# Spline routing: one-pass normalisation, four tiles at a time, counting by additions, ranks bank by bank

## The edit

ScalarE normalises the stream in one activation per tile, with scale and bias, where VectorE first subtracted the means. The loop over banks is written out: VectorE writes all normalised tiles into a buffer of their own (`x2`), from which they are also stored, so that GpSimd's copies fall away; TensorE turns four tiles into one PSUM bank, ScalarE signs the four in one instruction, and the index terms of a bank are added by one matmul. `chosen` is kept in the order of tiles. The scan over tiles becomes seven additions within chunks of eight tiles and sums over the chunks; TensorE adds the ranks chunk by chunk, with one more matmul per chunk, and VectorE multiplies and reduces each chunk as it comes. In the list stage, the product with the tile number moves to GpSimd.

```diff
-            less_index = sb("sp_less_index", [P, SPLINES + CLUSTERS], BF16)
+            less_index = sb("sp_less_index", [P, BANK_TILES, SPLINES + CLUSTERS], BF16)
...
-            chosen = sb("sp_chosen", [P, SPLINES, KEYS], BF16)
-            so_far = sb("sp_so_far", [P, SPLINES, KEYS], BF16)
-            after_first = sb("sp_after_first", [P, SPLINES, KEYS], BF16)
+            chosen = sb("sp_chosen", [P, KEYS, SPLINES], BF16)
+            CH = 8
+            CHUNKS = TILES // CH
+            so_far = sb("sp_so_far", [P, CHUNKS, CH, SPLINES], BF16)
+            ahead = sb("sp_ahead", [P, CHUNKS + 1, SPLINES], BF16)
...
-                    sp.wait_ge(s_copy, BANK_TILES + (n + 1) * CUT)
+                    sp.wait_ge(s_xs, (n + 1) * CUT)
                     sp.dma_start(xn_rows.rearrange("(t p) d -> p t d", p=P)[:, n * CUT:(n + 1) * CUT, :],
-                                 xn[:, n * CUT:(n + 1) * CUT, :]).then_inc(s_kept, 16)
+                                 x2[:, n * CUT:(n + 1) * CUT, :]).then_inc(s_kept, 16)
                 sp.wait_ge(s_kept, 48)
...
-                ch.mark(pool.memset(after_first[:], 1.0))
...
-                pool.iota(less_index[:, 0:SPLINES].rearrange("p (c l) -> p c l", c=CLUSTERS),
-                          pattern=[[0, CLUSTERS], [-1, PER_CLUSTER]], base=0, channel_multiplier=0,
+                pool.iota(less_index[:, :, 0:SPLINES].rearrange("p b (c l) -> p b c l", c=CLUSTERS),
+                          pattern=[[0, BANK_TILES], [0, CLUSTERS], [-1, PER_CLUSTER]], base=0, channel_multiplier=0,
                           allow_small_or_imprecise_dtypes=True).then_inc(s_const, 1)
...
-                def keep(i, n):
-                    for j in range(n):
-                        t = i * BANK_TILES + j
-                        pool.wait_ge(s_xs, t + 1)
-                        pool.tensor_copy(xn[:, t, :], xs[j][:]).then_inc(s_copy, 1)
-                bank_loop(pool, keep)
+                for n in range(3):
+                    pool.wait_ge(s_column, n + 1)
+                    if n >= 2:
+                        pool.wait_ge(s_list, n - 1)
+                    pool.tensor_tensor(holds[n % 2][:, :, 1, :], at_column[n % 2][:],
+                                       tile_no[:, n * CUT:(n + 1) * CUT, None].to_broadcast([P, CUT, COLUMNS]),
+                                       ALU.mult).then_inc(s_tile, 1)
...
-                dve.tensor_tensor(xn[:], resid[:], mean[:, :, None].to_broadcast([P, TILES, D]), ALU.subtract)\
-                    .then_inc(s_centred, 1)
+                dve.scalar_tensor_tensor(out=shift[:], in0=mean[:], scalar=-1.0, in1=rstd[:], op0=ALU.mult, op1=ALU.mult)\
+                    .then_inc(s_shift, 1)
...
-                def normalise(i, n):
-                    for j in range(n):
-                        t = i * BANK_TILES + j
-                        dve.wait_ge(s_xT_ps, t + 1)
-                        dve.wait_ge(s_copy, t + 1)
-                        dve.tensor_scalar(xs[j][:], xn[:, t, :], mean[:, ds(t, 1)], rstd[:, ds(t, 1)],
-                                          ALU.subtract, ALU.mult).then_inc(s_xs, 1)
-                bank_loop(dve, normalise)
+                for t in range(TILES):
+                    dve.tensor_scalar(x2[:, t, :], xn[:, t, :], mean[:, t:t + 1], rstd[:, t:t + 1],
+                                      ALU.subtract, ALU.mult).then_inc(s_xs, 1)
...
-                dve.tensor_tensor(chosen[:].rearrange("p s t -> p t s"), t_key[:],
-                                  t_max[:, :, None].to_broadcast([P, KEYS, SPLINES]), ALU.is_equal).then_inc(s_chosen, 1)
+                dve.tensor_tensor(chosen[:], t_key[:], t_max[:, :, None].to_broadcast([P, KEYS, SPLINES]),
+                                  ALU.is_equal).then_inc(s_chosen, 1)
 
                 dve.wait_ge(s_chosen, 1)
-                ch.step(dve.tensor_tensor_scan(so_far[:].rearrange("p s t -> p (s t)"),
-                                               after_first[:].rearrange("p s t -> p (s t)"),
-                                               chosen[:].rearrange("p s t -> p (s t)"), 0.0, ALU.mult, ALU.add))
+                by_chunk = chosen[:, 0:CHUNKS * CH, :].rearrange("p (c t) s -> p c t s", t=CH)
+                ch.mark(dve.tensor_copy(so_far[:, :, 0, :], by_chunk[:, :, 0, :]))
+                for t in range(1, CH):
+                    ch.sync()
+                    ch.mark(dve.tensor_tensor(so_far[:, :, t, :], so_far[:, :, t - 1, :], by_chunk[:, :, t, :], ALU.add))
+                ch.sync()
+                ch.mark(dve.tensor_copy(ahead[:, 1, :], so_far[:, 0, CH - 1, :]))
+                for c in range(2, CHUNKS + 1):
+                    ch.sync()
+                    ch.mark(dve.tensor_tensor(ahead[:, c, :], ahead[:, c - 1, :], so_far[:, c - 1, CH - 1, :], ALU.add))
+                ch.sync()
                 dve.sem_inc(s_before, 1)
...
-                                              chosen[:, :, c * CH:c * CH + n].rearrange("p s t -> p t s"), ALU.mult))
+                                              chosen[:, c * CH:c * CH + n, :], ALU.mult))
+                    ch.sync()
+                    ch.mark(dve.tensor_reduce(dest[:, c * CH:c * CH + n], rank[:, c * CH:c * CH + n, :], AX_X, ALU.add))
                 ch.sync()
-                ch.step(dve.tensor_reduce(dest[:], rank[:], AX_X, ALU.add))
                 ch.step(dve.tensor_copy(dest_i[:], dest[:]))
...
-                    ch.mark(dve.tensor_tensor(at_line[n % 2][:], line_no[:, None, :].to_broadcast([P, CUT, P]),
-                                              low[:, t:t + CUT, None].to_broadcast([P, CUT, P]), ALU.is_equal))
-                    dve.wait_ge(s_column, n + 1)
-                    ch.sync()
-                    dve.tensor_tensor(holds[n % 2][:, :, 1, :], at_column[n % 2][:],
-                                      tile_no[:, t:t + CUT, None].to_broadcast([P, CUT, COLUMNS]),
-                                      ALU.mult).then_inc(s_line, 1)
+                    dve.tensor_tensor(at_line[n % 2][:], line_no[:, None, :].to_broadcast([P, CUT, P]),
+                                      low[:, t:t + CUT, None].to_broadcast([P, CUT, P]), ALU.is_equal).then_inc(s_line, 1)
...
-                    nc.scalar.activation(xn[:, t, :], xn[:, t, :], ACT.Identity, scale=rstd[:, t:t + 1])\
-                        .then_inc(s_normed, 1)
+                    nc.scalar.activation(xn[:, t, :], resid[:, t, :], ACT.Identity, scale=rstd[:, t:t + 1],
+                                         bias=shift[:, t:t + 1]).then_inc(s_normed, 1)
...
-                def take_signs(i, n):
...
-                    act.wait_ge(s_score, (i + 1) * BANK_TILES + BANK_TILES)
+                def take_signs(b):
+                    act.wait_ge(s_xT_ps, b + 1)
+                    if b >= TRIO:
+                        act.wait_ge(s_score, b - TRIO + 1)
+                    n = len(BUNCHES[b]) * P
+                    nc.scalar.activation(signs[b % TRIO][:, 0:n], ps_x[b % TRIO][:, 0:n], ACT.Sign, bias=gb_cols[:, 1:2],
+                                         scale=gb_cols[:, 0:1]).then_inc(s_sign, 1)
+                def take_scores(i):
+                    act.wait_ge(s_score, bank_end(i))
                     scores = ps_r[:, i, 0:BANK_TILES * WIDTH].rearrange("p (t s) -> p t s", t=BANK_TILES)
-                    now = ds(i * BANK_TILES, BANK_TILES)
+                    now = slice(i * BANK_TILES, (i + 1) * BANK_TILES)
                     nc.scalar.copy(t_key[:, now, :], scores[:, :, 0:SPLINES]).then_inc(s_taken, 1)
                     nc.scalar.copy(c_key[:, now, :], scores[:, :, SPLINES:WIDTH]).then_inc(s_taken, 1)
 
-                bank_loop(act, take_signs)
+                taken = 0
+                for b in range(len(BUNCHES)):
+                    take_signs(b)
+                    if bank_end(taken) + 1 == b:
+                        take_scores(taken)
+                        taken += 1
+                for i in range(taken, BANKS):
+                    take_scores(i)
...
-                def turn_and_score(i, n):
...
-                bank_loop(pe, turn_and_score)
+                pe.wait_ge(s_const, 7)
+                def turn(b):
+                    pe.wait_ge(s_xs, BUNCHES[b][-1] + 1)
+                    if b >= TRIO:
+                        pe.wait_ge(s_sign, b - TRIO + 1)
+                    for j, t in enumerate(BUNCHES[b]):
+                        mm = nc.tensor.transpose(ps_x[b % TRIO][:, j * P:(j + 1) * P], x2[:, t, :], ident[:])
+                    mm.then_inc(s_xT_ps, 1)
+                def score(b):
+                    pe.wait_ge(s_sign, b + 1)
+                    for j, t in enumerate(BUNCHES[b]):
+                        i, k = t // BANK_TILES, t % BANK_TILES
+                        if k == 0:
+                            nc.tensor.matmul(ps_r[:, i, 0:BANK_TILES * WIDTH], ones[0:1, :],
```

(122 more changed lines are left out.)

## What the kernel has to compute

```python
    def _L1_ffn_ref(x, gamma, beta, Wd, spline_bases, spline_slopes, Wu, scale):
        NUM_TILES = 64
        TPC = 8
        GRID = 16
        EPS = 1e-05
        B, S, D = x.shape
        T, DH, _ = Wd.shape
        C = T // TPC
        N = B * S
        mu = x.mean(-1, keepdims=True)
        var = ((x - mu) ** 2).mean(-1, keepdims=True)
        xn = (x - mu) * jax.lax.rsqrt(var + EPS) * gamma + beta
        xf = xn.reshape(N, D)
        tile_sigs = jnp.sign(Wd.mean(axis=1))
        cluster_sigs = jnp.sign(tile_sigs.reshape(C, TPC, D).mean(1))
        in_sigs = jnp.sign(xf)
        best_c = jnp.argmax(in_sigs @ cluster_sigs.T, axis=-1)
        tile_scores = (in_sigs @ tile_sigs.T).reshape(N, C, TPC)
        sc = jnp.take_along_axis(tile_scores, best_c[:, None, None], axis=1)[:, 0, :]
        local_best = jnp.argmax(sc, axis=-1)
        tidx = best_c * TPC + local_best
        h = jnp.einsum('nd,nhd->nh', xf, Wd[tidx])
        hn = jax.nn.sigmoid(h)
        idx = jnp.clip((hn * GRID).astype(jnp.int32), 0, GRID - 1)
        base = jnp.take_along_axis(spline_bases[tidx], idx[..., None], axis=-1)[..., 0]
        slope = jnp.take_along_axis(spline_slopes[tidx], idx[..., None], axis=-1)[..., 0]
        local_pos = hn * GRID - idx.astype(h.dtype)
        hs = base + slope * local_pos
        y = jnp.einsum('nh,ndh->nd', hs, Wu[tidx]) * scale[tidx][:, None]
        return x + y.reshape(B, S, D)
...
    h = h + _L1_ffn_ref(_layernorm(h, axis=-1), L1_ffn_gamma, L1_ffn_beta, L1_ffn_Wd, L1_ffn_spline_bases, L1_ffn_spline_slopes, L1_ffn_Wu, L1_ffn_scale)
    return h
```

## The kernel as it stood

| | us |
|---|---|
| median of 3 runs (lowest, highest) | 1189.22 (1188.67, 1189.87) |
| the profiled execution: its time, its span | 1192.03, 1189.9 |
| routing stage in the trace | about 730 to 833 |
| second normalising, turning, signing and scoring | 757.07 to 783.21 |
| list of rows, from ranks to `to_row` | 819.7 to 833.3 |
| first product of 33 columns (L668), beside a GpSimd fill, and its second occurrence | 1.60, 0.18 |
| busy TensorE, VectorE, ScalarE, GpSimd over the span | 845.7, 704.3, 471.3, 612.0 |
| granted TensorE clock from 740 to 820 (share of full speed) | 0.50 |

### Profiler output for the unedited kernel

The page is one execution under the profiler, slowest core; times in us unless marked ns, Lnnn a source line. Parts: engine busy times, 40 slices in busy tenths (PEclk is TensorE's granted clock), DMA queues, the critical chain, the costliest instruction groups (busy, mean ns, idle before and its releaser), DMA issues. The chain is left out here.

```text
span 1189.9 us, 26717 instructions
## 1 busy us (share of the span) xinstructions
PE 845.7 (71%) x8367; PEld 664.9 (56%) x8367; DVE 704.3 (59%) x1599; ACT 471.3 (40%) x1032; POOL 612.0 (51%) x925
## 2 busy tenths in 40 slices
PE   5999999999865637999178893424367767776750
PEld 5777777777744526999155551211255555555540
DVE  1575565656545484666257785777266666566652
ACT  0333333333332223444033332520165666666651
POOL 2677677777763057775577741600414443444321
PEclk9999899999965557999668886555555555555555
DMA  7432333323202302345511100100488888888865
GB/s 258 164 119 93 111 121 121 120 93 115 77 1 92 106 1 67 92 98 84 196 34 33 33 16 2 49 25 0 104 199 200 211 212 209 202 208 207 203 154 156
DMA packets 94032, 136.46 MB, mean 115 GB/s; under 512 B 12560, under 2 KB 80704, under 8 KB 85152
## 3 DMA queue, kind: packets, MB, share of 16 engines
q1 hardware_dynamic: 69840, 78.13, 21.2%
q10 hardware_dynamic: 15248, 39.52, 13.9%
q0 software_dynamic: 8896, 18.24, 6.5%
HBM read 117.56 MB, written 18.22 MB: 114 GB/s over the span
## 5 line engine op out<-in xcount | busy, mean ns | idle before, releaser
L500 PE MATMUL pa_tokens<-pa_w_patch,pa_x 128*128 128x128 f32 x1216 | 173.1, 287 | 13.1 <-DMA pa_x<-in_x_tail 13.1
L500 PEld LDWEIGHTS pa_tokens<-pa_w_patch,pa_x 128*128 128x128 f32 x1216 | 149.9, 195 | 27.0 <-issue 22.5
L2023 POOL DMA_INDIRECT y_rows<-bl_y,sp_to_row x66 | 66.5, 1007 | 174.3 <-ACTq L2146 160.2
L2119 ACT COPY bl_table<-tables 128x768 bf16 x132 | 99.9, 828 | 47.9 <-PE bl_ps_looked_up L2240 27.0
L282 POOL TENSOR_TENSOR tables<-pa_tables_parts,unit_mask 128x256 bf16 (+1 forms) x192 | 114.9, 628 | 4.4 <-POOL pa_tables_parts L277 4.4
L1004 POOL DMA_INDIRECT ex_xring<-xn_rows,ex_from_row x80 | 85.5, 1068 | 28.6 <-issue 23.8
L265 POOL TENSOR_TENSOR pa_probs<-pa_probs,pa_rsum 66x528 f32<-66x528 f32 x64 | 68.7, 1074 | 54.4 <-DVE pa_rsum L386 54.3
L2230 PE MATMUL bl_ps_y<-bl_wu,bl_hsT 128*64 128x128 f32 x264 | 37.0, 434 | 77.9 <-ACT bl_hsT L2133 77.9
L2069 DVE TENSOR_REDUCE bl_looked<-bl_ps_looked_up 128x128 f32<-128x384 f32 x132 | 72.8, 555 | 26.9 <-PE bl_ps_looked_up L2240 25.8
L1223 POOL DMA_INDIRECT at_got<-picked_y,dest_row x66 | 69.2, 1049 | 35.3 <-issue 18.3
L2063 DVE TENSOR_SCALAR bl_hot<-bl_cells,bl_grid 128x2048 bf16<-128x2048 bf16 x66 | 46.7, 750 | 59.5 <-DMA bl_cells<-cells 59.5
(11 more groups left out here) (353 smaller groups left out, 1982.6 us busy)
## 6 DMA issues: line engine op xcount, KB each, us to landing
pa_x<-in_x SPq DMA_DIRECT2D x32, 1152.0 KB, 5.0
bl_cells<-cells ACTq DMA_DIRECT2D x33, 1024.0 KB, 7.7
bl_wu<-in_spline_wu SPq DMA_DIRECT2D x132, 65.0 KB
bl_wd<-in_spline_wd SPq DMA_DIRECT2D x132, 64.0 KB
picked_y<-ex_yring SPq DMA_DIRECT2D x40, 128.0 KB, 2.9
at_wd<-in_wd_sums SPq DMA_DIRECT2D x1, 4096.0 KB, 13.6
ex_w_all<-in_expert_w SPq DMA_DIRECT2D x1, 3600.0 KB, 13.2
xn_rows<-ex_xn SPq DMA_DIRECT2D x3, 704.0 KB, 7.0
```

Source lines behind the costliest of these rows:

```text
L500: mm = nc.tensor.matmul(ps_tok[:, t * D:(t + 1) * D], x_patch[t][:, c, :], w_patch[:, c, :], start=(c == 0), stop=(c == PC - 1))
L2023: pool.indirect_dma_start(out=y_rows, out_offset=bass.IndirectOffsetOnAxis(ap=to_row[:, c:c + 1], axis=0), in_=y[z][:, pair, :], in_offset ...
L2119: nc.scalar.copy(table[b][z][:].rearrange("p q n c -> p (q n c)"), tables[:, ts[b]].rearrange("p q n c u -> p (q n c u)")).then_inc(s_tab, 1)
```

## On the chip

New time over old: 0.9737, so faster.

The median of four executions of each kernel fell from 1189.55 to 1162.15 us, a ratio of 0.9737 (95% interval 0.9705 to 0.9770). The profiled execution spans 1160.8 us, against 1189.9. The whole gain lies in the routing stage: from its first `sp_mean` to the end of `sp_to_row` it takes 102.92 us before (730.37 to 833.29) and 74.50 after (729.25 to 803.75), 28.42 us less; the part behind it takes 356.6 and 357.1 us.

The account below looks back on a forecast made before the run. The prediction took the uncovered chain of short steps in the routing stage as the bound. Savings of 4.3 + 1 + 8 + 7.2 + 0.5 + 5.5 = 26.5 us gave 1162.5 us, between 1157.5 and 1168.0.

Parts of the forecast that it names:

- the stage is one chain: Routing stage, 730 to 833 us: short dependent steps with no other work covering them, so nearly every microsecond saved shortens the kernel.
- the loop: Normalising, turning, signing and scoring, 26.1 us before: predicted to take 18 us with start and tail, saving 8 us.
- the start of the stage: Routing stage's opening: whole-stream subtraction replaced by one product of 33 columns, about 4.3 us; dropped GpSimd fill, about 1 us.
- the marking: Marking of chosen tiles, 9.77 us with a scattered write: priced by a 2.49 us reduction over the same columns, saving 7.2 us.
- the estimate of 15 us for TensorE: In the loop: three tiles turned in 0.90 us, so some 15 us with the scores and five bank-wide additions.
- the clock was already at its lower level: TensorE's clock: already at its lower level, so no drop can cost more.
- VectorE's 33 steps: In the loop: VectorE alone needs 33 times 0.34 us, 11.2 us.
- The counting: Scan over tiles: becomes twelve short steps of about the same length, saving 0.5 us.
- The ranks: VectorE waited 5.83 us: tile order and bank-by-bank work leave about 1 us, products read faster; 5.5 us saved in all.
- The list: List stage: one product of three moves to GpSimd, whose collision with VectorE may eat the gain; 0, plus or minus 2.5 us.
- The feared stall: Unrolled code stalls engines about 3 us at nine bunches; with GpSimd collision 29 us lost, near 1192 us; slower: chance 0.02.

## Review

### Why the prediction was right, and which terms were off

The prediction was 1162.5 us, from a saving of 26.5 us in a stage that nothing overlaps; the median came to 1162.15, and the stage became 28.42 us shorter in the trace. The median fell by 27.4 us. That the stage is one chain, and which segments would shrink, was right. Two terms were mis-sized: the loop saved 3.7 us more than forecast and the start of the stage 2.8 less. That these misses nearly cancel is luck.

**The main cause.** The largest share is the loop that normalises, turns, signs and scores the tiles: 26.14 us before, 14.43 after. When the changed kernel handled the tiles one by one, with an index matmul for each and nothing else put back, the loop took 25.41 us; with tiles one by one alone, 22.10. TensorE's work per tile set its pace, at the lower clock. Bunches of four save 7.67 us, by estimate at least 1.0 of it through the clock as told below, and one index matmul per bank 3.31. VectorE's freedom to run ahead, GpSimd's dropped copies and the written-out loop come to 0.73 us together where TensorE's old work stands; their worth beside bunches of four is not shown. The second share is the marking of the chosen tiles, 7.28 us, and the third the shorter way from the totals to the ranks, 5.86 us.

**The loop, forecast to save 8 us, saved 11.71.** The step that failed is the estimate of 15 us for TensorE with 3 more for start and tail. It read the length of three turns, 0.90 us at the lower clock, as their price, 0.3 us each or 9.9 us for 33. After the change four turns at that clock start at 760.37 and the scores behind them at 761.26: 0.22 us each, by estimate 7.3 us for 33. TensorE's matmuls ran for 12.34 us in all, from 754.71 to 767.05, and start and tail took 2.09. VectorE's 33 steps, priced at 11.2 us in the same way, took 8.54, but they did not hold the loop. The forecast noted that the clock was already at its lower level and had no term for a rise. It rose inside the loop: four turns took 0.63 us instead of 1.10, and ScalarE became the limit. In two variants whose loop differs in nothing, but whose clock rose about 3 us later in it, the loop took 15.44 and 15.45 us, so the earlier rise accounts for about 1.0 us of the miss.

**The start of the stage, forecast at 5.3 us (4.3 for the subtraction, 1 for a dropped fill), saved 2.50.** The step that failed took ScalarE's 33 activations as unchanged. The subtraction went away, but the bias operand that replaced it lengthened each activation from 389 to 478 ns and its share of the chain of 33 from 0.295 to 0.388 us, 3.06 us in all. With the bias left out the 33 were back at 9.74 us, with the same source and the same GpSimd additions beside them. The Trainium skill, "ScalarE: Activation LUTs", section "What ACT_TABLE_LOAD costs", states that each per-partition pointer operand adds about 93 ns to an ACTIVATE; this trace agrees, with 89 ns in the length and 93 in the share of the chain. So this part saved 1.31 us instead of 4.3. The dropped fill gave 0.74 us: a wider `sp_less_index` fill of 0.95 us on GpSimd took its place. Another 0.45 us, which the forecast did not count, came mostly from a wait of 0.48 us ahead of the loop that is gone.

**The marking, forecast at 7.2 us, saved 7.28.** It was priced by a reduction over the same 2,240 columns, 2.49 us, and became 2.49 us. With the old layout put back alone it takes 9.77 us again, and 10.86 us are lost down to the rank sums. The counting, forecast at 0.5 us, saved 1.33, but by the new layout only: the same additions over the old layout took 6.37 us to the totals, longer than the scan's 5.26.

**The ranks, forecast at 5.5 us, saved 6.26.** Of this, 5.86 us is the time from the totals to the first product, 8.05 us before and 2.19 after. It stays at 2.19 with the marks in the old layout: five matmuls now run while VectorE still counts, and the first bank alone is finished before VectorE starts. How much the layouts alone would have given is open. In the old order eight matmuls of 512 columns lay in that time, 0.91 us apart; in the changed kernel two such matmuls start 0.40 us apart, so by estimate some 4 of the 5.86 us could have come without the new order.

**The list, forecast at 0 within 2.5 us, lost 0.66.** VectorE's second and third comparison of columns take 2.11 and 2.10 us beside GpSimd's product instead of 0.92, so VectorE's three rounds took 9.57 us instead of 10.23. Behind them the last product, 2.71 us on GpSimd against 0.92 on VectorE, held back TensorE: from VectorE's last step of the rounds to the arrival of the list it took 2.81 us instead of 1.49. The Trainium skill, "SBUF — State Buffer", section "SBUF: two separate sides", says that VectorE and GpSimd share one port pair under an exclusive lock, also where a VectorE step has two SBUF inputs and the GpSimd step reads SBUF. The rows agree: both delayed comparisons end 0.77 us after GpSimd's product, and all three products end 1.25 to 1.26 us after the VectorE step of 1.6 us that had started before them, as if each engine waited for the other. The product was not put back on VectorE in a run of its own.

**The feared stall** of unrolled code by about 3 us at each bunch, a price taken from no row, did not show: TensorE's rows run without a gap from 758 to 762 us.

### What to carry to other kernels

Where a stage is one dependent chain, price it segment by segment, and ask of every operand that is added what it costs per instruction: 33 short activations with one more per-partition operand gave back 3.06 of the 4.3 us that the dropped step had promised. Per-tile hand-overs between TensorE and ScalarE are worth bunching (7.67 us for 33 tiles here, at least some 1.0 of it through the clock), and a constant added per tile by a matmul of its own belongs into one matmul per bank (3.31 us). Lay an intermediate out as its writer and readers step through it, which was worth 10.86 us here. Finish the first part of a result alone so that the reader can start: with the marks in their old layout this still kept the 5.86 us. Price a run of like instructions by how far apart they start, not by the length of one: 0.22 us against 0.30 for a turn. Work that moves to another engine still counts where its last piece ends the chain.

### What the runs showed of the hardware

A compare of 2,240 columns written as bfloat16 at a step of 35 elements took 9.77 us, and 2.49 written in order. As one of two inputs, the same step made the rank products 1.05 us instead of 0.69.

TensorE's clock rose from 1.2 to 2.4 GHz in the middle of the loop with four tiles at a time, about 9.2 us after VectorE's first normalised tile in the changed kernel. In the kernel without the bias operand, and in the one with the marks laid out as before, it rose about 3 us later (12.4 and 12.5 us after it), and the same loop took 1.0 us longer. With tiles one by one and an index matmul for each it stayed at 0.50 throughout, though the rows show TensorE busy 3.93 of 4.00 us. What tells these cases apart was not settled.
